# Routing raw turned rows with centred weights, in two parts, in a four-layer kernel

## The edit

The raw rows `xs` are turned instead of the normalised ones. The mean of each column of the router's weights (a product with a matrix of 1/256) is subtracted from them, so that the mean of a row drops out of its logits, and the logits are multiplied by the row's reciprocal deviation. The softmax and the search for the two largest are done for the first six tiles, and then for the last two, whose logits lie in another bank. The turning and routing of the first graphs is placed some steps earlier. The last graph is normalised behind the search. Some clears move ahead of the last addition, a load of attention weights moves ahead of the last store, and GpSimd makes one gather of an unused tile before the first real one.

```diff
+            load_queries(0)
+            load_values(0)
             store_graph(B - 1)
             sp.dma_start(rq[:], rope_q).then_inc(S["att_in"], 16)
             sp.dma_start(rk[:], rope_k).then_inc(S["att_in"], 16)
-            load_queries(0)
-            load_values(0)
...
-        NORM_AT, TURN_AT, ROUTE_AT = (ALL, ALL + 2, ALL + 10), (ALL + 2, ALL + 4, ALL + 11), (ALL + 4, ALL + 6, ALL + 12)
+        NORM_AT, TURN_AT, ROUTE_AT = (ALL, ALL + 2, ALL + 10), (ALL, ALL + 1, ALL + 7), (ALL + 2, ALL + 3, ALL + 8)
...
                 def turn_graph(b):
-                    pe.wait_ge(S["norm_done"], NT * b + NT)
+                    pe.wait_ge(S["x1_added"], b + 1)
...
-                                              norm[:, NT * b + nt, c * P:c * P + P], ident[:])
+                                              xs[:, NT * b + nt, c * P:c * P + P], ident[:])
...
+                def router_means():
+
+                    pe.wait_ge(S["const_in"], 16 * 5)
+                    pe.wait_ge(S["mean_set"], 1)
+                    pe.wait_ge(S["z_copied"], ALL)
+                    for c in range(HC):
+                        mm = pe.matmul(bank[2][:, T * E0:(T + 1) * E0], work[:, 0:P], wr0[:, c, :], start=c == 0, stop=c == HC - 1)
+                    mm.then_inc(S["wr_mean"], 1)
...
                     for t in range(NT * b, NT * b + NT):
+                        dst = bank[3][:, (t - LEAD) * E0:(t - LEAD + 1) * E0] if t >= LEAD else bank[2][:, t * E0:(t + 1) * E0]
...
             act.wait_ge(S["zero_done"], 1)
+            act.wait_ge(S["lead_max"], 1)
+            act.activation(route[:, 0, 0:LEAD, 0:E0], route[:, 0, 0:LEAD, 0:E0], ACT.Exp).then_inc(S["lead_exp"], 1)
             act.wait_ge(S["rmax_done"], 1)
-            act.activation(route[:, 0, :, 0:E0], route[:, 0, :, 0:E0], ACT.Exp).then_inc(S["rexp_done"], 1)
+            act.activation(route[:, 0, LEAD:T, 0:E0], route[:, 0, LEAD:T, 0:E0], ACT.Exp).then_inc(S["rexp_done"], 1)
...
+            pool.memset(first_row[:], 0).then_inc(S["row_set"], 1)
+            pool.wait_ge(S["row_set"], 1)
+            pool.indirect_dma_start(
+                out=xg[:, 2, 0:P], out_offset=None, in_=ident_in,
+                in_offset=bass.IndirectOffsetOnAxis(ap=first_row[:], axis=0)).then_inc(S["xg_lead"], 16)
+            pool.wait_ge(S["xg_lead"], 16)
             pool.wait_ge(S["rows_out"], 16 * B)
...
+                    if k == ROUTE_AT[0]:
+                        dve.wait_ge(S["wr_mean"], 1)
+                        dve.tensor_tensor(wr0[:], wr0[:], bcast(bank[2][:, T * E0:(T + 1) * E0], 1, HC), ALU.subtract
+                                          ).then_inc(S["wr_centred"], 1)
                     if (r := round_at(k, 20)) is not None:
+                        if r == 2 * B - 1:
+                            dve.wait_ge(S["g_elu"], QUADS * 2 * B)
+                            dve.memset(ones[:], 1.0)
...
                 measure(2 * B - 1)
-                dve.memset(ones[:], 1.0)
...
-                normalise_graph(B - 1)
                 chain.restart()
...
+            def scaled_logits(ts, logits, ready, rms, done):
+
+                R = route[:, 0, ts, 0:E0]
+                dve.wait_ge(ready, 1)
+                dve.wait_ge(S["x_rms"], rms)
+                chain.link(dve.tensor_tensor(R, logits.rearrange("p (t e) -> p t e", e=E0), bcast(rstd[:, ts], 2, E0), ALU.mult))
+                chain.link(dve.tensor_reduce(rcol[:, 0, ts], R, X, ALU.max))
+                dve.tensor_tensor(R, R, bcast(rcol[:, 0, ts], 2, E0), ALU.subtract).then_inc(done, 1)
+
+            def two_largest(ts, ready):
+
+                R = route[:, 0, ts, 0:E0]
+                dve.wait_ge(ready, 1)
+                chain.link(dve.tensor_reduce(rcol[:, 1, ts], R, X, ALU.add))
+                chain.link(dve.reciprocal(rcol[:, 2, ts], rcol[:, 1, ts]))
+                chain.link(dve.tensor_tensor(padded[:, ts, 0:E0], R, bcast(rcol[:, 2, ts], 2, E0), ALU.mult))
+                for t in range(ts.start, ts.stop):
                     dve.max(rtop[:, t, :], padded[:, t, 0:8])
...
+                for t in range(ts.start, ts.stop):
                     dve.match_replace(kept[:, t, :], rtop[:, t, :], padded[:, t, :], -2.0)
                 chain.link(dve.engine_nop())
+
+            def router0():
+
+                scaled_logits(slice(0, LEAD), bank[2][:, 0:LEAD * E0], S["lead_ready"], 2 * B - 1, S["lead_max"])
+                two_largest(slice(0, LEAD), S["lead_exp"])
+                scaled_logits(slice(LEAD, T), bank[3][:, 0:NT * E0], S["logit_ready"], 2 * B, S["rmax_done"])
+                two_largest(slice(LEAD, T), S["rexp_done"])
...
                 dve.scalar_tensor_tensor(weight, chosen, 0.25, padded[:, :, 0:E0], ALU.mult, ALU.mult)
+                normalise_graph(B - 1)
                 dve.wait_ge(S["count_ready"], 1)
...
+            dve.memset(work[:, 0:P], 1.0 / D).then_inc(S["mean_set"], 1)
```

More of the change, by code:

```diff
@@ L127, in build @@
         eps = sb("eps", [P, 2])
+        first_row = sb("first_row", [P, 1], I32)
         minus_half = sb("minus_half", [P, NT])
@@ L312, in build @@
             "ctx_in", "ind_in", "x_lead", "x_var", "x_base", "x_rms", "ind_done", "zero_done", "wa_done", "row_zeroed",
+            "mean_set", "wr_mean", "wr_centred", "lead_ready", "lead_max", "lead_exp", "row_set", "xg_lead",
             "chosen_done", "earlier_done", "count_ready", "owner_done", "hot_done", "kind_done", "put_done", "place_done", "idx_ready", "idx_done", "rows_out",
@@ L383, in build @@
         Q_BANK, S_BANK, PT_BANK, O_BANK, W_BANK = bank[0:2], bank[2:4], bank[4], bank[5], bank[6:8]
+        LEAD = T - NT
         BLOCKS = 2 * KV
@@ L699, in route_graph @@
                     if b == 0:
-                        pe.wait_ge(S["const_in"], 16 * 5)
-                        pe.wait_ge(S["z_copied"], ALL)
+                        pe.wait_ge(S["wr_centred"], 1)
                     for t in range(NT * b, NT * b + NT):
+                        dst = bank[3][:, (t - LEAD) * E0:(t - LEAD + 1) * E0] if t >= LEAD else bank[2][:, t * E0:(t + 1) * E0]
                         for c in range(HC):
-                            mm = pe.matmul(bank[2][:, t * E0:(t + 1) * E0], actT[:, c, t * P:t * P + P],
-                                           wr0[:, c, :], start=c == 0, stop=c == HC - 1)
+                            mm = pe.matmul(dst, actT[:, c, t * P:t * P + P], wr0[:, c, :], start=c == 0, stop=c == HC - 1)
+                    if b == B - 2:
+                        mm.then_inc(S["lead_ready"], 1)
                     if b == B - 1:
@@ L734, in graph_attention @@
                             route_graph(b)
+                    if k == ROUTE_AT[0] - 1:
+                        router_means()
                 turn_graph(B - 1)
@@ L1569, in finish_second, with normalise_graph @@
                 chain.link(dve.tensor_scalar(bT1[:], bT[:], -1.0, None, ALU.add))
+            def normalise_graph(b):
+                dve.wait_ge(S["x_rms"], B + b + 1)
+                for t in (NT * b, NT * b + 1):
+                    dve.tensor_scalar(norm[:, t, :], xs[:, t, :], mv[:, t, 0:1], rstd[:, t:t + 1],
+                                      ALU.subtract, ALU.mult).then_inc(S["norm_done"], 1)
             def graph_attention():
@@ L1667, in add_x1 @@
                     dve.tensor_tensor(rows, FEAT[:], rows, ALU.add).then_inc(S["x1_added"], 1)
[L1669 to L1674, removed]
                 measure(0)
@@ L1703, in graph_attention @@
                         divide(j)
+                    for b in range(B - 1):
+                        if k == NORM_AT[b]:
+                            normalise_graph(b)
                     if (j := quad_at(k, 4)) is not None:
                         elu(j)
+                    if k == ROUTE_AT[0]:
+                        dve.wait_ge(S["wr_mean"], 1)
+                        dve.tensor_tensor(wr0[:], wr0[:], bcast(bank[2][:, T * E0:(T + 1) * E0], 1, HC), ALU.subtract
+                                          ).then_inc(S["wr_centred"], 1)
                     if (r := round_at(k, 20)) is not None:
+                        if r == 2 * B - 1:
+                            dve.wait_ge(S["g_elu"], QUADS * 2 * B)
+                            dve.memset(ones[:], 1.0)
+                            dve.memset(padded[:], -1.0)
+                            dve.memset(marks[:, :, T:], 0.0)
+                            chain.link(dve.memset(same_e[:], 1.0))
+                            dve.memset(same_e[:, :, 0:1], 0.0)
                         add_x1(r)
@@ L1709, in graph_attention @@
                         measure(r)
-                    for b in range(B - 1):
-                        if k == NORM_AT[b]:
-                            normalise_graph(b)
                 measure(2 * B - 1)
-                dve.memset(ones[:], 1.0)
[L1715 to L1718, removed]
-                normalise_graph(B - 1)
@@ L1720, in graph_attention @@
-                chain.restart()
```

(7 more changed lines are left out.)

## The computation

```python
x = x + _L0_xattn_ref(ctx_512, _layernorm(x), ...)
x = x + _L0_ffn_ref(_layernorm(x), w_router, w_gate, w_up, w_down)
...
def _layernorm(x, axis=-1, eps=1e-05):
    m = jnp.mean(x, axis=axis, keepdims=True)
    v = jnp.var(x, axis=axis, keepdims=True)
    return (x - m) / jnp.sqrt(v + eps)

def _L0_ffn_ref(hidden_states, w_router, w_gate, w_up, w_down):
    x = hidden_states.reshape(-1, 256)
    probs = jax.nn.softmax(x @ w_router, axis=-1)
    top_vals, top_idx = jax.lax.top_k(probs, 2)
    out = jnp.zeros_like(x)
    for e in range(8):
        w_e = jnp.sum(jnp.where(top_idx == e, top_vals, 0.0), axis=-1)
        h = jax.nn.silu(x @ w_gate[e] * 0.5) * (x @ w_up[e]) @ w_down[e] * 0.25
        out = out + w_e[:, None] * h
    return out
```

## The kernel as it stood

| | |
|---|---|
| Time, median of 3 (lowest, highest) | 1103.57 us (1103.07, 1104.69) |
| The profiled execution's own time | 1102.88 us |
| Its span in the profile | 1101.0 us |
| Mean granted TensorE clock | 0.948 |
| TensorE busy | 1006.5 us, 91% |
| VectorE busy | 868.8 us, 79% |
| ScalarE busy | 613.7 us, 56% |
| GpSimd busy | 430.9 us, 39% |

### Profiler output for the unedited kernel

One profiled execution on the slowest core, in us unless ns is written; L12 is line 12 of the kernel. 1 busy time (PEld: TensorE's weight loads), 2 busy tenths in 40 slices (PEclk: granted clock), 3 DMA queues, 4 the chain that ended last, 5 costly groups with the idle time before them and its releaser, 6 DMA issues.

```text
span 1101.0 us, 20158 instructions
## 1 busy us (share of the span) xinstructions
PE 1006.5 (91%) x5934; PEld 821.6 (75%) x5934; DVE 868.8 (79%) x2642; ACT 613.7 (56%) x1748; POOL 430.9 (39%) x372
## 2 busy tenths in 40 slices
PE   4788877999996489999999999999998999999997
PEld 2455545466663368999999999999887888888886
DVE  6999996577773889878777877777868888788877
ACT  4789983533232377777787777777952222222231
POOL 5798892633321233323332333222422232233231
PEclk9968887699998699999999999999999999999999
DMA  9700003011113111010101000000011111111111
GB/s 286 257 1 2 1 2 110 27 47 49 44 39 117 60 39 49 1 39 2 49 1 40 13 23 1 2 1 1 15 30 29 44 43 52 48 43 44 56 43 38
DMA packets 49459, 49.25 MB, mean 45 GB/s; under 512 B 4896, under 2 KB 42464, under 8 KB 49376
## 3 DMA queue, kind: packets, MB, share of 16 engines
q1 hardware_dynamic: 45888, 40.83, 11.8%
q0 software_dynamic: 2208, 6.03, 1.8%
q10 hardware_dynamic: 1280, 1.38, 0.5%
HBM read 43.11 MB, written 5.11 MB: 44 GB/s over the span
## 4 chain that ended last, share of the span: by engine, by line
PE 71%; DVE 12%; ACT 7%; POOL 5%; issue 4%; DMA 1%; SPq 0%; DVEq 0%; ACTq 0%; POOLq 0%
PE bank L57 13%; PE bank L58 13%; PE bank L59 13%; PE bank L957 6%; PE bank L978 4%; PE bank L852 4%; PE bank L860 4%; PE bank L879 4%; PE bank L967 3%; PE bank L979 2%; POOL rest L1418 2%; POOL alpha L1421 1%; DVE alpha L1626 1%; ACT alpha L1069 1%; ACT alpha L1054 1%
## 5 line engine op out<-in xcount | busy, mean ns | idle before, releaser
L1483 POOL TENSOR_TENSOR rot_s<-swap,rq 128x512 f32<-128x512 f32 x64 | 88.5, 1384 | 194.7 <-ACT swap L1261 194.6
L1137 ACT ACTIVATE silu<-bank 128x512 f32<-128x512 f32 x66 | 39.4, 598 | 173.6 <-PE bank L59 173.6
L2066 DVE TENSOR_TENSOR o_ring<-bank,o_ring 128x256 fp32r<-128x256 f32 x128 | 54.2, 424 | 80.2 <-ACT o_ring L1290 78.7
L1274 ACT ACTIVATE prob<-prob,pmin 128x128 f32<-128x128 f32 (+1 forms) x256 | 113.3, 447 | 5.4 <-DVE pmin L2047 5.4
L957 PE MATMUL bank<-kv,norm 128*128 128x128 f32 (+1 forms) x512 | 106.1, 330 | 6.1 <-DVE norm L2040 5.9
L1889 DVE SCALAR_TENSOR_TENSOR xs<-bank,wt,xs 128x256 f32<-128x256 f32 x264 | 109.0, 476 | 0.1
L1439 POOL TENSOR_TENSOR gate_r<-gate_w,gate_r 128x256 fp32r<-128x256 f32 x31 | 36.4, 1175 | 177.3 <-ACT gate_r L1130 177.3
L1290 ACT ACTIVATE o_ring<-bank 128x256 fp32r<-128x256 f32 x128 | 48.3, 378 | 76.4 <-PE bank L979 76.3
L57 PE MATMUL bank<-wo_r,o_ring 128*128 128x256 f32 x256 | 82.5, 322 | 0.0
L1867 DVE TENSOR_TENSOR hidf<-silu,bank 128x512 f32<-128x512 f32 x66 | 45.4, 688 | 44.9 <-ACT silu L1137 43.2
L2059 DVE TENSOR_SCALAR prob<-prob,pinv 128x128 f32<-128x128 f32 (+1 forms) x256 | 76.9, 343 | 4.6
(11 more groups left out here) (304 smaller groups left out, 3087.0 us busy)
## 6 DMA issues: line engine op xcount, KB each, us to landing
gate_w<-in_Wg SPq DMA_DIRECT2D x33, 128.0 KB, 2.1
up_w<-in_Wu SPq DMA_DIRECT2D x33, 128.0 KB, 2.3
down_w<-in_Wd SPq DMA_DIRECT2D x33, 128.0 KB, 2.3
w_all<-in_w_gate SPq DMA_DIRECT2D x8, 512.0 KB, 10.5
w_all<-in_w_up SPq DMA_DIRECT2D x8, 512.0 KB, 10.3
w_all<-in_w_down SPq DMA_DIRECT2D x8, 512.0 KB, 10.6
wq_g<-in_Wq SPq DMA_DIRECT2D x4, 1024.0 KB, 5.8
wo_g<-in_Wo SPq DMA_DIRECT2D x4, 1024.0 KB, 5.5
```

What stands on the lines that cost most here:

```text
L1274: ins = act.activation(prob[:, u % 4, nt * P:nt * P + (nt + 1) * P], prob[:, u % 4, nt * P:nt * P + (nt + 1) * P], ACT.Exp, bias=pmin[:, u ...
L1483: pool.tensor_tensor(rot_s[:, m % 2].rearrange("p (b n) -> p b n", b=2), swap[:, m % 2].rearrange("p (b n) -> p b n", b=2), bcast(tab[:, 1 ...
```

## Forecast, written ahead of the run

Bound by a chain of short dependent steps in the handover from graph attention to the expert layer. Raw rows and shorter search gain 4.4 us, less 0.6 and 0.3: about 3.5 us, giving 1100.1 us, range 1097.3 to 1102.8.

## Measured

Change in run time: -0.25%.

The changed kernel takes 1100.68 us (median of 7 runs, 1099.26 to 1102.19) where the kernel before takes 1103.57 us (median of 7 runs, 1103.07 to 1105.11). The ratio is 0.9975 with a 95% interval of 0.9966 to 0.9985, so it is faster by 1.7 to 3.8 us.

What follows compares the result with a forecast made beforehand.

Steps and rivals of the forecast that it cites:

- Raw rows: Last graph, before routing: rows turned at once without waiting for statistics and normalisation, so logits ready 3.0 us earlier.
- The search in two parts: Logits to two largest marked: 2.4 us instead of 3.7; first six tiles end 0.6 us behind the last logits.
- the handover: From graph attention to the expert layer: short dependent steps, TensorE with little to do; gain about 3.5 us.
- What is given back: Near the end of graph attention: moved clears, centring of weights and extra copies cost perhaps 0.3 us; VectorE's six tiles, 0.6.
- Two chains that meet: After the handover: turned gathered rows (from 205.22) and ScalarE's sigmoids (end 206.16) should both move by the same amount.
- The trial gather: Before the first real gather: may shorten only the gather's chain, not ScalarE's, so nothing was counted for it.
- The way to the other side: First expert tiles: granted clock rises two 7.3 us stretches later, losing 5.5 us, about 1105.6 us; chance of slower 0.06.
- The sum: Whole handover, passed on to the end: gain about 3.5 us, predicted time 1100.1 us; chance of faster 0.76.

Runs made afterwards that it cites:

- second profile of the change: The changed kernel run and profiled once more with no edit; measured 1101.44 us, ratio 0.9981 (0.9966 to 0.9996) against the kernel before.

## Looking back

### Why the prediction was right, and where one term was too small

**The main cause of the measured outcome.** The kernel is 2.9 us faster (1103.57 to 1100.68 us) because the last graph's rows no longer wait for their statistics, deviation and normalisation before they are turned for the router. From the end of the last addition to the last logits the traces show 6.8 us before and 3.8 us after. With the wait for the statistics and the deviation alone put back, and all the rest of the change kept, TensorE idled 2.24 us between the addition and the turning, and the kernel took 1103.85 us, against 1101.44 us for the change and 1103.53 us for the kernel before, timed beside it: the whole gain was gone. The loads moved ahead of the last store may be a condition for it: that store starts at 191.25 us in the changed kernel and at 183.35 before, and the loads would have stood behind it. No run took them back.

**Raw rows, forecast 3.0 us from the last addition to the last logits.** Right: 6.78 to 3.79 us is 3.0 (3.60, so 3.2 us, in the second profile of the change).

**The search in two parts, forecast 0.8 us** (1.4 us of shorter search less 0.6 us in which the first six tiles hold VectorE). The trace nearly agrees: from the last logits to the ranking product it took 4.21 us before and 3.53 and 3.62 us in the two profiles after, with the last two tiles starting 0.7 us behind their logits. But the search is no longer what the ranking product waits for. The prediction took TensorE to have little to do in the handover. From 186 to 190 us it is busy all the time, before and after: behind the last logits come the similarity's features, which take 3.67 us. Before, it idled 0.61 us between them and the ranking product; in both profiles of the change it does not, and the marks were ready 0.24 and 0.14 us before the product began. So a still shorter search would earn nothing more. With the search in one part it took 4.47 us. The time did not show it (1100.59 us with one part, 1101.44 us for the change beside it, intervals overlapping).

**What is given back, forecast "perhaps 0.3 us" for clears, centring and copies.** This is the term that was mis-sized. Counted from a common mark, the start of the weighted sum of the next to last quad of heads in graph attention, the last addition ended 2.4 and 2.65 us later (13.30 and 13.54 us after it instead of 10.89). Nearly all of that was lost by the start of the last weighted sum (7.00 and 7.24 us after the mark instead of 4.75). Two causes were seen, a third was hidden behind them, and a fourth was offset:

- ScalarE works in order. The copy of the second graph's turned rows had been placed ahead of exponentials that were ready, and its source was still behind a weighted sum on TensorE. ScalarE stood 2.91 us there; before, it stood 0.4 us at the first such copy, with the exponentials already done. The Trainium skill, in "Trainium Architecture — The Big Picture", section "Inside one NeuronCore", says that each engine has its own instruction stream and that they meet only through semaphores. The trace agrees: the copy waited for TensorE's turning, the exponentials behind it did not pass it, and the 2.91 us are what this meeting cost.
- TensorE's clock. The weighted sum ahead of that copy took 1.94 and 1.80 us, at granted clocks of 0.50 and 0.55 (0.50 is 1.2 GHz), where at 1.00 (2.4 GHz) it takes 1.07. In one execution with the same placement at full clock, that of the kernel with the search in one part, ScalarE stood 1.55 us and the addition came 1.05 us later than before instead of 2.4.
- The centring. With the early steps it was covered by ScalarE's wait: TensorE had other products between the means' product and the first routing and did not idle there. With the steps of the kernel before put back for the first two graphs, it came to the front: 0.51 us of product and 0.63 us of waiting on TensorE ahead of the last weighted sum, and the addition was still 1.23 us late; the time was 1100.80 us against 1101.44, not resolved. With the centring left out as well, the addition was 0.15 us late and the time 1099.66 us.
- The clears. In the changed kernel TensorE had the last product ahead of the addition done at 181.96, and VectorE, still clearing buffers, began the addition at 182.32. These 0.3 us are about what the forecast gave to all of the terms. They do not show in the total, since that product took 0.66 us at a granted clock of 1.00, where the kernel before took 1.12 us at 0.50. TensorE had idled 1.79 us ahead of it before, and 0.70 us in the changed kernel; whether the clock follows from that was not tested.

The first, the third and the fourth could be read from the diff; the prediction gave all of it one small figure and did not ask for how long each new instruction would make its engine stand.

**Two chains that meet, the gather and the similarity on ScalarE, forecast to move together.** Right: the turned gathered rows and the last sigmoid each moved by 0.97 us from the beginning of the span in the profiles (1.2 us from the mark). The trial gather shortens the first real gather's instruction from 1.23 to 0.95 us, and the sigmoids end later than the gathered rows are turned, so it was right to count nothing for it.

**The way to the other side, a granted clock that rises later at the first expert tiles.** It did not come: between the first and the second tile's gate product the traces show 7.20 and 7.22 us before, 6.73 and 7.01 us after.

**The sum.** Forecast 3.5 us, measured 2.9 (1.7 to 3.8 by the interval). That it came so near is in part luck, with a term put at 0.3 us that measured 2.4 and 2.65 in the two profiles of the change. In the traces the handover, from the mark to the second gate product, is shorter by 1.3 and 1.7 us in the two profiles of the change and by 2.5 us in the execution with the search in one part, whose weighted sum was at full clock. In the second profile of the change 1.3 of the 2.0 us by which its span is shorter than that of the kernel before lie ahead of the mark. So the mean gain would depend on how often that sum meets the half clock, which two profiles do not settle, and on the time ahead of the mark, which varied by 2.1 us (168.15 to 170.27) between profiles of all kernels; whether the change has a part in that is open.

### What to carry to other kernels

Where a product follows a normalisation, the mean can go into the weights and the deviation behind the product; this takes the statistics off the path, and here that was 3.0 us of a chain in which the whole change earned 2.9. When work is placed earlier in a software pipeline, look at each engine that works in order for what stands behind the moved instruction and for when its source is ready: an instruction of 0.6 us held ScalarE for 2.9 us. And when an experiment takes one wait away and the time stays, read what ends the next wait before the theory is dropped.

### What was not expected of the hardware

The same instructions ahead of the change's first moved step ran at different granted clocks in different executions. From 153 to 158 us the profiles of the kernel before, and of the changed kernel with the old steps or with the search in one part, show 1.00; the first profile of the change shows 0.50, as does the second from 150 on, and the one with the wait for the statistics put back shows 0.90. The first instruction that the placement moves comes at 165.7 us in the first profile of the change and at 164.2 in the second. The Trainium skill, in "TensorE: Matmul & The Clock Gate", section "What's actually happening", calls the number of slow products at a kernel's start variable from run to run. These traces show such a difference 150 us into a kernel. Whether the early steps favour the half clock at the mark (three of four profiles, against none of four with the old ones) or this is chance was not settled.
